# Linear-attention features: positive softmax half by eight biased ScalarE exponentials with accumulated sums

**Trace summary.** The page is one execution under the profiler, slowest core; times in us unless marked ns, Lnnn a source line. Parts: engine busy times, 40 slices in busy tenths (PEclk is TensorE's granted clock), DMA queues, the critical chain, the costliest instruction groups (busy, mean ns, idle before and its releaser), DMA issues.

```text
span 278.4 us, 5533 instructions; the slowest of 8 cores (275.0 to 278.4 us)
## 1 busy us (share of the span) xinstructions
PE 232.7 (84%) x2103; PEld 161.9 (58%) x2103; DVE 218.5 (78%) x490; ACT 139.6 (50%) x268; POOL 107.9 (39%) x107
## 2 busy tenths in 40 slices
PE   1879979989896887528859969999987999899993
PEld 0433433333343573215638757878676989789992
DVE  6887767899987699989989797778886676567554
ACT  2437756788874646523545546454532252442320
POOL 5714171000011002588988888787775000100000
PEclk9999968999998999957997999999999999999998
DMA  5999900000000000000000000000000000000000
GB/s 108 246 200 186 308 28 1 4 1 3 3 1 0 4 1 0 0 0 1 2 0 2 0 4 2 0 2 2 0 2 2 2 5 0 0 2 19 0 0 21
DMA packets 9961, 8.10 MB, mean 29 GB/s; under 512 B 3600, under 2 KB 8784, under 8 KB 9936
## 3 DMA queue, kind: packets, MB, share of 16 engines
q1 hardware_dynamic: 9504, 7.74, 11.5%
q10 hardware_dynamic: 432, 0.02, 0.1%
HBM read 7.46 MB, written 0.26 MB: 28 GB/s over the span
## 4 chain that ended last, share of the span: by engine, by line
PE 50%; DVE 26%; issue 7%; POOL 7%; ACT 6%; DMA 2%; SPq 1%; ACTq 0%; DVEq 0%
PE bank L1052 44%; DVE left L956 3%; DVE left L939 3%; DVE fsum L932 2%; DVE fmin L925 2%; POOL left L537 2%; POOL left L528 2%; POOL left L530 2%; DVE right L759 2%; ACT right L625 2%; PE bank L1297 2%; DVE xn L795 1%; DMA left<-in_L_attn_W_o_u 1%; DVE fmax L926 1%; DVE right L747 1%
## 5 line engine op out<-in xcount | busy, mean ns | idle before, releaser
L1052 PE MATMUL bank<-right 128*32 128x256 f32 (+3 forms) x496 | 53.9, 371 | 6.8 <-DMA right<-NMT 2.2
L831 DVE TENSOR_REDUCE NM<-bank 128x1 f32<-128x512 f32 x64 | 40.7, 683 | 9.4 <-PE bank L1052 9.3
L1052 PEld LDWEIGHTS bank<-right 128*32 128x32 f32 (+2 forms) x496 | 20.3, 105 | 36.6 <-issue 11.8
L625 ACT ACTIVATE right<-bank 128x512 f32<-128x512 f32 x64 | 34.6, 595 | 10.3 <-PE bank L1052 10.2
L537 POOL TENSOR_TENSOR left<-left,frec 128x1024 f32<-128x1024 f32 x16 | 30.6, 1910 | 4.8 <-DVE frec L933 4.7
L669 ACT ACTIVATE left<-left 128x1024 f32<-128x1024 f32 x16 | 16.9, 1057 | 29.8 <-POOL left L530 29.8
L1052 PE MATMUL bank<-right,w 128*128 128x256 f32 x128 | 30.6, 382 | 0.3 <-DVE right L1018 0.3
L1052 PE MATMUL bank<-left,right 128*32 128x128 f32 x672 | 21.7, 275 | 5.4 <-DVE left L939 5.3
L710 ACT ACTIVATE right<-bank 128x256 f32<-128x256 f32 x32 | 12.2, 384 | 26.5 <-PE bank L1052 21.7
L1018 DVE TENSOR_TENSOR right<-right,bank 128x256 f32<-128x256 f32 x32 | 13.3, 420 | 15.3 <-ACT right L710 15.1
L1052 PEld LDWEIGHTS bank<-left,right 128*32 128x32 f32 x672 | 17.4, 110 | 13.4 <-DVE left L939 10.4
(11 more groups left out here) (209 smaller groups left out, 433.4 us busy)
## 6 DMA issues: line engine op xcount, KB each, us to landing
w<-in_L_ffn_W SPq DMA_DIRECT2D x2, 1024.0 KB, 11.9
left<-in_L_attn_Wq SPq DMA_DIRECT2D x1, 512.0 KB, 6.1
left<-in_L_attn_Wk SPq DMA_DIRECT2D x1, 512.0 KB, 7.0
wv<-in_L_attn_Wv SPq DMA_DIRECT2D x1, 512.0 KB, 5.2
wo<-in_L_attn_Wo SPq DMA_DIRECT2D x8, 64.0 KB, 4.8
right<-NMT SPq DMA_DIRECT2D x32, 1.0 KB
left<-in_L_wmod SPq DMA_DIRECT2D x1, 384.0 KB, 7.6
xin<-in_L_attn_x SPq DMA_DIRECT2D x1, 256.0 KB, 4.1
```

What stands on the lines that cost most here:

```text
L625: nc.scalar.activation(PT[:, 2 * (q % 2):2 * (q % 2) + 2, x, :], bank[3 + p % 3][:, :].rearrange("p (c t) -> p c t", c=2), ACT.Exp, scale= ...
L831: nc.vector.tensor_reduce(NM[:, i, h:h + 1], bank[u % 3][:, :], AX.X, ALU.max, negate=True).then_inc(S["s1_red"], 1)
L1052: return nc.tensor.matmul(o, l, r, start=start, stop=stop)
```

**Timings so far.**

| what | value |
|---|---|
| time, median of 3 runs | 280.72 us |
| time of the profiled execution | 280.46 us |
| span of its slowest core | 278.4 us |
| busy over the span: PE, DVE, ACT, POOL | 84%, 78%, 50%, 39% |
| first and last exponential of the features (line 669) | start at 112.7 and 204.6 us |
| busy in 188 to 200 us: PE, DVE, ACT, POOL | 12.00, 9.71, 6.54, 9.20 us of 12.00 |

**Reference program.**

```python
def _feature_map(t, K):
    f = jnp.einsum('hdf,bhld->bhlf', K, t)
    feats = jnp.concatenate([jax.nn.softmax(f, axis=-1), jax.nn.softmax(-f, axis=-1)], axis=-1)
    return jnp.maximum(feats, EPS)
...
qf = _feature_map(q, Kq)
kf = _feature_map(k, Kk)
kv = jnp.cumsum(kf[:, :, :, None, :] * v[..., None], axis=2)
o = jnp.einsum('bhlf,bhldf->bhld', qf, kv)
z = jnp.einsum('bhlf,bhlf->bhl', qf, jnp.cumsum(kf, axis=2)) + EPS
o = o / z[..., None]
```

**Patch.** The maxima are now written negated. For the positive half, ScalarE reads `FR` directly and runs one exponential per head (64 elements a row) with the negated maximum as its bias, and each also accumulates its sum into `fsum`. GpSimd only forms min - f; one ScalarE exponential of 512 elements follows, and VectorE sums only that half's 8 groups. `FR` is now given back when the unit's exponentials are done, instead of when GpSimd is.

```diff
--- before.py
+++ after.py
@@ -520,14 +520,10 @@
 
             def f_shift(u):
 
-                F = feature_rows(u)
-                raw = FR[:, u % 2]
                 pool.wait_ge(S["min_ready"], u + 1)
                 if u >= 8:
                     pool.wait_ge(S["kv_ps"], 2 * (u // 2) - 6)
-                nc.gpsimd.tensor_tensor(F[:, :, D1:F1], fmin[:, u % 2, :].unsqueeze(2).broadcast_to([P, 8, D1]), raw, ALU.subtract)
-                pool.wait_ge(S["max_ready"], u + 1)
-                nc.gpsimd.tensor_tensor(F[:, :, 0:D1], raw, fmax[:, u % 2, :].unsqueeze(2).broadcast_to([P, 8, D1]),
+                nc.gpsimd.tensor_tensor(feature_rows(u)[:, :, D1:F1], fmin[:, u % 2, :].unsqueeze(2).broadcast_to([P, 8, D1]), FR[:, u % 2],
                                         ALU.subtract).then_inc(S["m_ready"], 1)
 
             def f_sum(u):
@@ -661,12 +657,21 @@
             def f_raw(u):
                 act.wait_ge(S["f_ps"], 3 * (u // 2) + u % 2 + 1)
                 if u >= 2:
-                    act.wait_ge(S["m_ready"], u - 1)
+                    act.wait_ge(S["e_ready"], u - 1)
                 nc.scalar.copy(FR[:, u % 2], feature_bank(u)).then_inc(S["raw_ready"], 1)
 
             def f_exp(u):
+                F = feature_rows(u)
+                if u >= 2:
+                    act.wait_ge(S["r_ready"], u - 1)
+                if u >= 8:
+                    act.wait_ge(S["kv_ps"], 2 * (u // 2) - 6)
+                act.wait_ge(S["max_ready"], u + 1)
+                for h in range(8):
+                    nc.scalar.activation(F[:, h, 0:D1], FR[:, u % 2, h], ACT.Exp, bias=fmax[:, u % 2, h:h + 1],
+                                         accum_out=fsum[:, u % 2, 2 * h:2 * h + 1])
                 act.wait_ge(S["m_ready"], u + 1)
-                nc.scalar.activation(feature_rows(u), feature_rows(u), ACT.Exp).then_inc(S["e_ready"], 1)
+                nc.scalar.activation(F[:, :, D1:F1], F[:, :, D1:F1], ACT.Exp).then_inc(S["e_ready"], 1)
 
             def value(h):
                 act.wait_ge(S["f_ps"], 3 * h + 3)
@@ -921,15 +926,15 @@
                 f = FR[:, u % 2]
                 dve.wait_ge(S["raw_ready"], u + 1)
                 if u >= 2:
-                    dve.wait_ge(S["m_ready"], u - 1)
+                    dve.wait_ge(S["e_ready"], u - 1)
                 nc.vector.tensor_reduce(fmin[:, u % 2, :], f, AX.X, ALU.min).then_inc(S["min_ready"], 1)
-                nc.vector.tensor_reduce(fmax[:, u % 2, :], f, AX.X, ALU.max).then_inc(S["max_ready"], 1)
+                nc.vector.tensor_reduce(fmax[:, u % 2, :], f, AX.X, ALU.max, negate=True).then_inc(S["max_ready"], 1)
 
             def f_sum(u):
                 dve.wait_ge(S["e_ready"], u + 1)
                 if u >= 2:
                     dve.wait_ge(S["n_ready"], u - 1)
-                step(nc.vector.tensor_reduce(fsum[:, u % 2, :], feature_rows(u).rearrange("p h (s f) -> p (h s) f", s=2), AX.X, ALU.add))
+                step(nc.vector.tensor_reduce(fsum[:, u % 2, 1::2], feature_rows(u)[:, :, D1:F1], AX.X, ALU.add))
                 nc.vector.reciprocal(frec[:, u % 2, :], fsum[:, u % 2, :]).then_inc(S["r_ready"], 1)
 
             def mask(k):
```

**Predicted.** The prediction took a serial loop of about 6.3 us a unit to bound nine feature units, with TensorE nearly full. It summed 280.7 + 12.6 + 3 - 2 to about 294 us, range 285 to 305.

**Outcome.** The kernel now needs 1.9% more time.

| | before | after |
|---|---|---|
| time, median of the fast runs | 279.37 us (3 runs) | 285.1 us (4 runs) |
| profiled execution | 280.46 us | 284.88 us |
| span of its slowest core | 278.4 us | 282.9 us |
| busy share PE, DVE, ACT, POOL | 84%, 78%, 50%, 39% | 83%, 73%, 62%, 33% |

The ratio is 1.0191, with a 95% interval of 1.0151 to 1.0231: slower by a little over 5 us. A fourth run of the kernel before, of 300.13 us, was a slow one and is left out. VectorE and GpSimd have less to do, ScalarE has 35 us more.

What follows compares the result with a forecast made beforehand.

Steps and rivals of the forecast that it cites:

- the direction: Whole kernel: slower by over 2% at a chance of 0.84, within 2% at 0.12, faster by over 2% at 0.04.
- what the loop loses: Serial loop, about 151 to 208 us: two GpSimd subtractions (2.05 us) and the 1024-element exponential (1.06 us) leave, about 3.1 us.
- 0.25 us each: Serial loop on ScalarE: it keeps its length only if the eight small exponentials take no more than about 2.0 us.
- 0.42 us for each of the eight: Serial loop on ScalarE: price of each small exponential with its sum, 3.4 us in all, lengthening the loop by 1.4 us.
- the 356 ns it started from: ScalarE: taken as a 128-element exponential with a bias tile, giving an estimated 300 to 350 ns for 64 elements.
- 12.6 had been forecast for nine: Serial loop, about 151 to 208 us: nine feature units with the loop longer by 1.4 us cost 12.6 us.
- the units just ahead of it: Two or three units before the nine, where the loop nearly binds: a cost of about 3 us more.
- what comes back early: First six units or so, where VectorE binds through quantisation work: halving its 1208 ns sum returns some 2 us.
- shortening the loop can give little: Serial loop, about 151 to 208 us: TensorE is nearly full there too, while lengthening the loop costs in full.
- the 275 us that the forecast had called the best: Way to the other side: small exponentials overlap to 0.2 us each, the loop shortens to TensorE's limit, about 275 us at best.

**Why the prediction was wrong.**

**Main cause.** The features are made in sixteen units, 0 to 15, and from unit 7 on each passes through one serial loop: mask, minimum, maximum, exponentials, read of the denominator, reciprocal, division, next mask. The kernel got a little over 5 us slower because the eight biased exponentials with stored sums stand in this loop, ahead of the read of the denominator, where two GpSimd subtractions and one wide exponential had stood. They take longer than what they replaced, and the loop grew from 6.12 to 6.88 us a unit. Two measurements show it: with the stored sums alone taken out (VectorE summing all in both) the time fell from 285.5 to 278.5 us; and with the denominator's read moved ahead of the exponentials, all work kept, the kernel took 272.8 us, 12.3 less, where the same move gave the kernel before only 4.5.

**Right: the direction and what the loop loses.** The forecast was that about 3.1 us leave the loop (two subtractions and the wide exponential), and that the maximum and a 512-element exponential come in with about 1.1 us. The chain after shows 0.6 and 0.52 us. It also named 0.25 us each as the price of the eight at which the loop keeps its length. Without the stored sums they cost 0.24 us each, the closest minima stood 6.11 us apart as before the change, and the kernel ran at 0.9955 of the time before.

**Wrong, the largest term: 0.42 us for each of the eight.** Measured is 0.33 us from start to start, 2.67 us for all instead of 3.4. The forecast took 300 to 350 ns for the exponential, which was right (337 ns), though the 356 ns it started from are no exponential's: that row is the read of the denominator, an identity with a bias, out of PSUM. But it set the price above the instruction's own duration, and so counted the stored sum in and the overlap of neighbours hardly at all. Start to start an exponential costs 0.24 us and the instruction that stores its sum adds 0.09, although its own row says 189 ns. The Trainium skill, "ScalarE: Activation LUTs", section "What ACT_TABLE_LOAD costs", has about 280 ns plus 0.833 ns an element for an activation whose bias is a pointer operand, and an overlap of about 93 ns between neighbours. By that page 64 elements take an estimated 333 ns and 0.24 us from start to start; the trace agrees, with 337 ns and 0.24 us. For such a train of small instructions the durations must not be added up; starts must be subtracted. So the loop grew by 0.76 us and not by 1.4, and the eight spacings of the last nine units lost 5.6 us on a core with the low clock only briefly, where 12.6 had been forecast for nine. What stands behind the last minimum grew by another 0.5 us.

**About right: the units just ahead of it.** Some 3 us were forecast for the two or three units where the loop nearly binds. Between units 5 and 7 the kernel lost 1.9 to 2.5 us. Part of this is early gain that was waited away: with VectorE's full sum put back on top of the stored ones, the units up to 5 took 2.1 us longer and this stretch lost only 1.0. So the agreement is in part luck.

**Wrong: what comes back early.** Forecast were 2 us, from VectorE's halved sum. Between the minima of units 0 and 5 the gain was 4.0 us. The sum explains 2.1 of them: four times 1.21 - 0.68 us, and with the full sum put back this stretch grew from 24.4 to 26.6 us. The other 1.85 us were not foreseen. Two VectorE instructions that had run into GpSimd's second subtraction have 1.44 of them. The kernel before, VectorE and then GpSimd, core 1:

```profile
109.34 1.06 DVE L753 TENSOR_SCALAR right<-right 128x352 f32<-128x352 f32 x1
...
112.54 1.25 DVE L759 SCALAR_TENSOR_TENSOR right<-right 128x352 f32<-128x352 f32 x1
```

```profile
109.07 1.14 POOL L530 TENSOR_TENSOR left<-right,fmax 128x512 f32<-128x512 f32 x1
...
112.08 1.32 POOL L530 TENSOR_TENSOR left<-right,fmax 128x512 f32<-128x512 f32 x1
```

The same two VectorE instructions in the changed kernel, where that subtraction is gone:

```profile
108.62 0.34 DVE L758 TENSOR_SCALAR right<-right 128x352 f32<-128x352 f32 x1
...
111.09 0.53 DVE L764 SCALAR_TENSOR_TENSOR right<-right 128x352 f32<-128x352 f32 x1
```

Each falls by 0.72 us, from 1.06 to 0.34 and from 1.25 to 0.53. Before, each ended within 0.4 us behind a GpSimd subtraction that was under way when it began. Without the stored sums, and with VectorE's full sum, this stretch took 26.56 us against 28.41. The remaining 0.4 us stand in two later instructions on 128x352, which took 0.40 and 2.20 us before the change and 0.28 and 1.90 with all sums on VectorE and the second subtraction gone. The Trainium skill, "SBUF — State Buffer", section "Who interferes with whom", says that a VectorE instruction in a two-port mode, or with two SBUF inputs against a GpSimd one that reads SBUF, shares a port pair with GpSimd, and that the later one waits. These rows fit it. That the port is the reason was not tested apart; that VectorE's instructions are shorter in the kernels without that subtraction is what the rows show.

**Not forecast: TensorE's clock.** With the 6.9 us loop six of eight cores show a granted clock of 0.82 to 0.88 at 165 to 180 us, and units 7 to 15 then take 57.6 instead of 56.0 us. The low stretch begins near 162 us, with TensorE busy throughout, and meets the step from unit 10 to 11: 9.08 us on these cores, 7.42 on one with a short low stretch, and 7.07 on cores of the kernel with all sums on VectorE on top, where the clock was 1.00 from 150 to 180 us. So it costs 1.6 to 2.0 us. Ahead of it, at 150 to 165 us, TensorE was busy for 11.7 of 15 us where it had been 12.8 on most cores before the change; but the cores that keep 1.00 at 165 to 180 us had 11.7 to 12.2 as well, so this figure does not tell them apart. Where the stored sums were kept and VectorE summed all groups on top, the loop was as long and three of eight cores showed 0.85 to 0.87 there. With the stored sums out, and in both kernels with the denominator read first, no core shows it there. The kernel before had 1.00 there as well, but 0.89 on two cores a little earlier. The low clock comes along with the longer loop; what exactly starts it stays open.

**The sum.** On core 1 the way from the first minimum to the last grew by -4.0 + 2.5 + 5.6 + 1.6, in all 5.8 us before rounding. It began 0.7 us earlier, and what stands behind it took 0.5 us more, so the core's span grew by 5.6. The measured times differ by 5.3 us (means) to 5.7 (medians). Forecast were 13.6 (12.6 + 3 - 2). The gap to 5.8 is, rounded, the loop's 7 us that did not come, 2 us more of early gain and 0.5 us less loss just ahead of the loop, less the clock's 1.6.

**Also wrong in part: "shortening the loop can give little".** TensorE's busy row was nearly full, but with modelled ends. Opening the loop by the same reordering gave the kernel before 4.5 us (275.2 us), and 12.3 us to the changed one. The changed kernel then ran below the 275 us that the forecast had called the best.

**What to carry to other kernels.**

Ask of work that moves to another engine what stands behind it in that engine's fixed order. Here 2.67 us of small exponentials cost 5 us of kernel time ahead of a 0.35 us read, and gained 2.4 us behind it (272.8 against 275.2 us with the read first in both). Price small ScalarE instructions by start-to-start spacing, count the separate one that stores an accumulated sum, and when work leaves GpSimd look for VectorE instructions that end just behind GpSimd's.

**What the runs showed of the hardware that was not expected.**

- Storing an accumulated sum on ScalarE is an instruction of its own: 189 ns in its row, 0.09 us in the spacing. 128 of them cost 7.0 us of kernel time (285.5 against 278.5 us) while the loop was closed.
- One and the same VectorE instruction on 128x352 took 1.06 us beside a GpSimd subtraction and 0.34 us without it.
